# The first tile of a gated two-branch layer: x laid out block by block, the first weight in halves, constants and table loads ahead of it

## What was changed

- The host lays x out so that each block [128 channels x 512 positions] is contiguous in memory. Before, each channel's row held its four blocks' positions side by side: a block's transfer took 2 KB of every 8 KB, a whole tile 8 KB rows; now a whole tile is 2 KB rows.
- The taus, Wn2 and bn2 ride in the tensor `vecs` instead of in three small ones: one transfer of constants in place of four.
- x block 0 is issued on ScalarE's queue. The subject weight's block 0 comes in two halves of 256 columns, the right one first. ScalarE copies right half, block column 1, and, once the identity has been added, block column 0; the matmuls of each of the first three blocks take output blocks in the order 2, 3, 1, 0.
- VectorE sets a zero tile for the warm-ups (12 instead of 14), works the small constants first, and makes the high part of x block 0. ScalarE does the exponentials and the dummy Gelu, each of which brings its table load, ahead of the first weight.
- The first read of an id goes without its bounds. The high and low parts of soma weight block 2 move behind those of y.

```diff
--- before.py
+++ after.py
@@ -48,18 +48,20 @@
 QUADS = 4
 QP = P // QUADS
 LOW_AT = QP
-WARM_UPS = 14
+WARM_UPS = 12
 PAIR = 2
 
 
 V_BG, V_BSOMA, V_BTEMP, V_BN1, V_BLEND = 0, 4, 8, 12, 13
 V_BETA = V_BLEND + 8
-V_COLS = 25
-
 S_COLS = 1 + D
-
-
-def build(nc, x_t, ids, w_subj, b_subj, w_g, w_n1, w_n2, w_soma, w_temp, w_out, vecs, scal, bn_2, gamma, beta, out):
+V_SCAL = V_BETA + 4
+V_WN2 = V_SCAL + S_COLS
+V_BN2 = V_WN2 + D
+V_COLS = V_BN2 + 1
+
+
+def build(nc, x_t, ids, w_subj, b_subj, w_g, w_n1, w_soma, w_temp, w_out, vecs, gamma, beta, out):
     mod_dram = nc.dram_tensor("mod_rows", (D * N,), F32).ap()
     out_v = out.rearrange("b (t j p) e -> (b t) j p e", p=P, j=KT)
 
@@ -103,11 +105,8 @@
         vec = sb("vec", [P, V_COLS])
         half_b = sb("half_b", [P, V_BN1])
         bsubj = sb("bsubj", [P, BATCH, KT])
-        w2raw = sb("w2raw", [P, D])
         w2wide = sb("w2wide", [P, P])
         unused = sb("unused", [P, 1])
-        sca = sb("sca", [P, S_COLS])
-        bn2 = sb("bn2", [D, 1])
         half_bn2 = sb("half_bn2", [D, 1])
         decay = sb("decay", [P, 1 + D])
         exps = sb("exps", [P, 1 + D])
@@ -139,6 +138,9 @@
         late_in = [sem(f"late_in{k}") for k in range(KT)]
         ident_zero, ident_done = sem("ident_zero"), sem("ident_done")
         diag_done = sem("diag_done")
+        warm_zero = sem("warm_zero")
+        w0_part = sem("w0_part")
+        w0_right = sem("w0_right")
         w_hi, w_lo = sem("w_hi"), sem("w_lo")
         w1_hi, w1_lo = sem("w1_hi"), sem("w1_lo")
         n2_hi, n2_done = sem("n2_hi"), sem("n2_done")
@@ -215,12 +217,8 @@
         def _(sp):
             sp.dma_start(idt[:], ids).then_inc(ids_in, 16)
 
-            def load_x0(c):
-                sp.dma_start(xraw[:, c], x_t[0, :, c]).then_inc(x0_in[c], 16)
-
-            load_x0(0)
             sp.wait_ge(ids_in, 16)
-            sid = [sp.value_load(idt[0:1, 0:1], min_val=0, max_val=w_subj.shape[0] - 1)]
+            sid = [sp.value_load(idt[0:1, 0:1])]
 
             def load_weight(i):
                 src, k, _, _ = slices[i]
@@ -228,10 +226,12 @@
                 buf, landed, _ = staged(i)
                 sp.dma_start(buf, rows_k).then_inc(landed, 16)
 
-            for k in range(KT):
+            w0_rows = w_subj[bass.ds(sid[0], 1), 0].rearrange("s p e -> p (s e)")
+            sp.dma_start(stage[0][:, 2 * P:], w0_rows[:, 2 * P:]).then_inc(w0_right, 16)
+            sp.dma_start(stage[0][:, :2 * P], w0_rows[:, :2 * P]).then_inc(stage_in[0], 16)
+            for k in range(1, KT):
+                sp.dma_start(xraw[:, k], x_t[0, k]).then_inc(x0_in[k], 16)
                 load_weight(k)
-                if k + 1 < KT:
-                    load_x0(k + 1)
             load_weight(AT_N1)
             sid.append(sp.value_load(idt[0:1, 1:2], min_val=0, max_val=w_subj.shape[0] - 1))
             for b in range(BATCH):
@@ -242,7 +242,7 @@
                     sp.wait_ge(w_lo, i - SLOTS + 1)
                 load_weight(i)
             sp.wait_ge(xl, KT)
-            sp.dma_start(xraw[:], x_t[1]).then_inc(x_in, 16)
+            sp.dma_start(xraw[:], x_t[1].rearrange("k p t -> p k t")).then_inc(x_in, 16)
             for i in range(AT_TEMP, AT_OUT):
                 sp.wait_ge(w_lo, AT_TEMP if i == AT_OUT - 1 else i - SLOTS + 1)
                 load_weight(i)
@@ -251,7 +251,7 @@
 
             def load_x(n):
                 sp.wait_ge(xl, n * KT)
-                sp.dma_start(xraw[:], x_t[bass.ds(n, 1)].rearrange("a p k t -> p (a k) t")).then_inc(x_in, 16)
+                sp.dma_start(xraw[:], x_t[bass.ds(n, 1)].rearrange("a k p t -> p (a k) t")).then_inc(x_in, 16)
 
             def store(n, rows=KT):
                 for j in range(rows):
@@ -331,9 +331,14 @@
             def first_subject_layer():
 
                 for k in range(KT - 1):
-                    pe.wait_ge(w_hi, AT_L0 + k + 1)
                     pe.wait_ge(xl, k + 1)
-                    for o in range(KT):
+                    if k == 0:
+                        pe.wait_ge(w0_part, 1)
+                    for o in (2, 3, 1, 0):
+                        if k == 0 and o == 1:
+                            pe.wait_ge(w0_part, 2)
+                        if o == (2 if k else 0):
+                            pe.wait_ge(w_hi, AT_L0 + k + 1)
                         pe.matmul(psB[:, o], cols(wl0, k, o)[HI], xs_sgs[:, k, HI], start=k == 0, stop=False)
                         pe.matmul(psB[:, o], cols(wl0, k, o)[HI], xs_sgs[:, k, LO], start=False, stop=False)
                     weights(AT_L0 + k + 1)
@@ -565,9 +570,9 @@
                 last_output_layer(n)
 
 
-            pe.wait_ge(ident_done, 1)
+            pe.wait_ge(warm_zero, 1)
             for _ in range(WARM_UPS):
-                pe.matmul(psA[:, 0, 0:P], ident[:], ident[:], start=True, stop=True)
+                pe.matmul(psA[:, 0, 0:P], w2wide[:], w2wide[:], start=True, stop=True)
             first_subject_layer()
             weights(AT_N1 + 1)
             hidden(0, psA[:, 3])
@@ -585,9 +590,7 @@
         @block.scalar
         def _(act):
             act.dma_start(vec[:], vecs).then_inc(small_in, 16)
-            act.dma_start(sca[:], scal.partition_broadcast(P)).then_inc(small_in, 16)
-            act.dma_start(w2raw[:], w_n2).then_inc(small_in, 16)
-            act.dma_start(bn2[:], bn_2).then_inc(small_in, 16)
+            act.dma_start(xraw[:, 0], x_t[0, 0]).then_inc(x0_in[0], 16)
 
             def split_weight(i):
                 buf, landed, count = staged(i)
@@ -813,22 +816,30 @@
                 act.wait_ge(x0_in[k], 16)
                 act.activation(xs_sgs[:, k, HI], xraw[:, k], ACT.Copy).then_inc(xh, 1)
 
-            high_x0(0)
+            act.wait_ge(exp_ready, 1)
+            act.activation(exps[:], vec[:, V_SCAL:V_SCAL + S_COLS], ACT.Exp).then_inc(exp_done, 1)
+            act.activation(bexp[:], bexp[:], ACT.Exp).then_inc(exp_done, 1)
+
+            act.activation(unused[:], vec[:, V_SCAL:V_SCAL + 1], ACT.Gelu)
+            act.wait_ge(w0_right, 16)
+            act.activation(wl0[:, 0, HI, 2 * P:], stage[0][:, 2 * P:], ACT.Copy).then_inc(w0_part, 1)
+            act.wait_ge(stage_in[0], 16)
+            act.activation(wl0[:, 0, HI, P:2 * P], stage[0][:, P:2 * P], ACT.Copy).then_inc(w0_part, 1)
             for k in range(KT):
-                split_weight(k)
+                if k == 0:
+                    act.wait_ge(diag_done, 1)
+                    act.activation(wl0[:, 0, HI, 0:P], stage[0][:, 0:P], ACT.Copy).then_inc(w_hi, 1)
+                else:
+                    split_weight(k)
                 if k + 1 < KT:
                     high_x0(k + 1)
-                if k == KT - 2:
-                    act.wait_ge(exp_ready, 1)
-                    act.activation(exps[:], sca[:], ACT.Exp).then_inc(exp_done, 1)
-                    act.activation(bexp[:], bexp[:], ACT.Exp).then_inc(exp_done, 1)
-
-                    act.activation(unused[:], sca[:, 0:1], ACT.Gelu)
-            for i in range(AT_N1, AT_SOMA + 3):
+            split_weight(AT_N1)
+            for i in range(AT_SOMA, AT_SOMA + 2):
                 split_weight(i)
             act.wait_ge(bsubj_in, 16 * BATCH)
             high_y0()
-            split_weight(AT_SOMA + 3)
+            for i in range(AT_SOMA + 2, AT_SOMA + 4):
+                split_weight(i)
             full_y0()
             split_weight(AT_G)
             hidden(0, psA[:, 3])
@@ -918,19 +929,18 @@
 
             def small_constants():
                 dve.memset(ctx_last[:], 0.0)
-                dve.memset(w2wide[:], 0.0)
                 link(dve.memset(tr_last[:], 0.0))
-                dve.wait_ge(small_in, 16 * 4)
+                dve.wait_ge(small_in, 16)
                 bl = [vec[:, V_BLEND + d * KT:V_BLEND + (d + 1) * KT] for d in range(D)]
                 link(dve.tensor_tensor(bmax[:], bl[0], bl[1], ALU.max))
                 for d in range(D):
                     m = dve.tensor_tensor(bexp[:, d], bl[d], bmax[:], ALU.subtract)
                 m.then_inc(exp_ready, 1)
-                dve.tensor_scalar(half_bn2[:], bn2[:], 0.5, None, ALU.mult)
+                dve.tensor_scalar(half_bn2[:], vec[0:D, V_BN2:V_BN2 + 1], 0.5, None, ALU.mult)
                 dve.tensor_scalar(half_b[:], vec[:, 0:V_BN1], 0.5, None, ALU.mult).then_inc(setup, 1)
 
             def decays_and_blend():
-                link(dve.tensor_copy(w2wide[:, 0:D], w2raw[:]))
+                link(dve.tensor_copy(w2wide[:, 0:D], vec[:, V_WN2:V_WN2 + D]))
                 dve.tensor_copy(wn2[:, 1], w2wide[:])
                 dve.tensor_copy(wn2[:, 0], w2wide[:]).then_inc(n2_hi, 1)
                 dve.wait_ge(n2_hi, 1)
@@ -1195,19 +1205,27 @@
                 last_soma_gate(n)
                 norm(n, last=True)
 
+            dve.memset(w2wide[:], 0.0).then_inc(warm_zero, 1)
+            small_constants()
+            dve.wait_ge(x0_in[0], 16)
+            dve.tensor_copy(xs_sgs[:, 0, HI], xraw[:, 0]).then_inc(xh, 1)
```

(25 more changed lines are left out.)

## What the kernel has to compute

```python
x = x + einsum('bnh,boh->bno', x, W_subj[ids]) + b_subj[ids]          # subject layer, 512 x 512 per batch row
# the second layer, on that x (E = 512, D = 2 traces)
ctx    = causal_ema(x, tau_ctx)
gated  = x * sigmoid(concat([x, ctx]) @ Wg.T + bg)
h1     = gelu(x @ Wn1.T + bn1)                                         # 128 wide
mod    = 0.5 + sigmoid(h1 @ Wn2.T + bn2)                               # D wide
traces = [causal_ema(gated * mod[..., d:d+1], tau_raws[d]) for d in range(D)]
temporal = sum_d softmax(blend, 0)[d] * traces[d]
gate   = sigmoid(temporal @ Wtemp.T + btemp)
soma   = gelu(x @ Wsoma.T + bsoma)
out    = x + layernorm((soma * gate) @ Wout.T) * gamma + beta
```

## Baseline

| | |
|---|---|
| median of 3 runs | 563.39 us (563.34 to 563.53) |
| the profiled execution | 563.32 us, its span 561.2 us |
| PE busy | 554.1 us, 99% |
| DVE busy | 490.3 us, 87% |
| ACT busy | 220.8 us, 39% |
| POOL busy | 76.7 us, 14% |
| mean granted TensorE clock | 0.998 |

### One profiled run, no edit

How to read it: one execution, slowest core, us unless ns; L and a number is a source line. 1 busy time by engine, 2 the same in 40 slices (tenths; PEclk the granted TensorE clock), 3 DMA queues, 4 the chain that set the end, 5 groups by cost and what they waited for, 6 DMA issues and landing times.

```text
span 561.2 us, 7029 instructions
## 1 busy us (share of the span) xinstructions
PE 554.1 (99%) x2444; PEld 458.3 (82%) x2444; DVE 490.3 (87%) x746; ACT 220.8 (39%) x366; POOL 76.7 (14%) x100
## 2 busy tenths in 40 slices
PE   8999999999999999999999999999999999999996
PEld 7788888888788888888888888888888888888884
DVE  4899999798898988889898997979979799799967
ACT  5981644323633144341454216341172422633240
POOL 0000014100150004200042000520005100061002
PEclk9999999999999999999999999999999999999999
DMA  7743120413004300143002230031400311005102
GB/s 242 257 128 107 37 76 0 134 21 111 0 20 132 85 27 0 75 150 77 36 1 75 77 112 1 0 114 37 112 0 0 114 37 39 0 1 150 39 0 75
DMA packets 30094, 37.86 MB, mean 67 GB/s; under 512 B 3046, under 2 KB 19686, under 8 KB 29174
## 3 DMA queue, kind: packets, MB, share of 16 engines
q1 hardware_dynamic: 29490, 37.40, 22.2%
q10 hardware_dynamic: 580, 0.15, 0.1%
HBM read 20.73 MB, written 8.42 MB: 52 GB/s over the span
## 4 chain that ended last, share of the span: by engine, by line
PE 83%; DVE 8%; issue 4%; ACT 3%; DMA 1%; POOL 0%; SPq 0%; DVEq 0%; POOLq 0%; ACTq 0%
PE psA L318 12%; PE psA L320 12%; PE psA L319 12%; PE psB L318 11%; PE psB L320 11%; PE psB L319 11%; PE psA L489 4%; PE psA L490 4%; PE psA L493 4%; DVE tr L985 2%; DVE cts L907 1%; PE psA L570 1%; ACT ys L625 1%; DVE tr L1043 1%; ACT y L624 1%
## 5 line engine op out<-in xcount | busy, mean ns | idle before, releaser
L871 POOL TENSOR_TENSOR res<-res,beta_b 128x512 f32<-128x512 f32 x28 | 51.3, 1863 | 386.7 <-DVE xs_sgs L907 386.7
L1043 DVE TENSOR_TENSOR_SCAN tr<-decay,tr_last,tr 128x512 f32<-128x512 f32 x64 | 78.5, 1268 | 0.0
L684 ACT ACTIVATE cts<-tr 128x512 fp32r<-128x512 f32 x32 | 20.3, 635 | 98.7 <-DVE tr L1050 98.5
L907 DVE TENSOR_TENSOR cts<-tr,cts 128x512 fp32r<-128x512 f32 x64 | 50.7, 793 | 5.8 <-ACT cts L684 5.8
L985 DVE TENSOR_TENSOR_SCAN tr<-decay,ctx_last,y 128x512 f32<-128x512 f32 x32 | 53.4, 1710 | 0.0
L707 ACT ACTIVATE th<-psA,half_b 128x512 f32<-128x512 f32 x24 | 16.5, 689 | 80.8 <-PE psA L320 80.8
L904 DVE SCALAR_TENSOR_TENSOR tr<-th,blend,mod 128x512 f32<-128x512 f32 x64 | 45.3, 749 | 1.1
L318 PE MATMUL psB<-xs_sgs,wl 128*128 128x512 f32 x116 | 45.3, 390 | 0.0
L320 PE MATMUL psB<-xs_sgs,wl 128*128 128x512 f32 x116 | 45.1, 389 | 0.0
L319 PE MATMUL psB<-xs_sgs,wl 128*128 128x512 f32 x116 | 45.1, 389 | 0.0
L489 PE MATMUL psA<-wout,xs_sgs 128*128 128x512 f32 x112 | 43.7, 390 | 0.1
(11 more groups left out here) (183 smaller groups left out, 1253.2 us busy)
## 6 DMA issues: line engine op xcount, KB each, us to landing
res<-normed SPq DMA_DIRECT2D x64, 128.0 KB, 2.7
out<-res SPq DMA_DIRECT2D x31, 256.0 KB, 2.0
xraw<-in_x_t SPq DMA_DIRECT2D x7, 1024.0 KB, 5.0
mod<-mod_rows SPq DMA_DIRECT2D x8, 512.0 KB, 3.7
xraw<-in_x_t SPq DMA_DIRECT2D x4, 256.0 KB, 5.0
res<-in_w_subj SPq DMA_DIRECT2D x4, 256.0 KB, 5.1
res<-in_w_g SPq DMA_DIRECT2D x4, 256.0 KB, 3.7
res<-in_w_temp SPq DMA_DIRECT2D x4, 256.0 KB, 3.1
```

The lines of the kernel that those rows point to most:

```text
L684: act.activation(cts[:, tr_slot(c), HI], tr0[:, c % 2], ACT.Copy).then_inc(bl_hi, 1)
L871: pool.tensor_tensor(res[:, j], res[:, j], beta_b[:], ALU.add).then_inc(res_beta, 1)
L907: return dve.tensor_tensor(dst, a, bits(hi), ALU.subtract)
L1043: dve.tensor_tensor_scan(buf, decay[:, 1 + d:2 + d].to_broadcast([P, N]), buf, tr_last[:, d, c:c + 1], ALU.mult, ALU.add).then_inc(trace, 1)
```

## A guess before measuring

The prediction took TensorE to set the time, with its start waiting for the first weight's chain: 563.39 - 1.2 = 562.19 us, less up to 0.15 of idle, gave 562.1 us, range 561.4 to 562.9.

## Measured

Run time stayed within half a per cent, down by 0.24%.

The changed kernel takes 562.16 us (median of 22 executions, 561.40 to 562.99), the kernel before 563.50 beside it (22, 563.14 to 563.94): ratio 0.9976, interval 0.9970 to 0.9982, 1.34 us less. The profiled execution of the changed kernel took 562.99 us with a span of 560.8, so it is the slowest of its 22.

A forecast was written before the change was run, and what follows sets the result against it.

The forecast's parts named there:

- Nothing is changed in the matmuls, so only the start or gaps can move: TensorE, whole kernel: every real matmul stays, so the change can only move the start, or open or close gaps.
- ScalarE becomes the gate of the start: Start of the first tile: ScalarE's steps through the half copy end at about 5.6 us, first matmul near 5.7.
- 1.2 us saved at the start: TensorE's first real matmul, at 6.89 us before, comes near 5.7: 1.2 us saved.
- The 0.15 us idle before 20 us goes too: TensorE up to 20 us: most of its 0.15 us idle should go, taking up to 0.15 us off.
- Blocks 1 to 3 come as much earlier: x in the first tile: a condition of the gain; contiguous blocks should land faster, block 3's copy no longer behind the table load.
- VectorE's margin covers 1.3 us: Later work: TensorE never waited for VectorE from 40 to 60 us, so its margin was expected to cover 1.3 us.
- The reordered first tile may put VectorE behind: First tile: VectorE falls behind with nothing to spare; with late x pieces 565 us; slower by over 0.2% had chance 0.07.
- 2 KB pieces may land late: Each tile: x in 2 KB instead of 8 KB pieces lands late; with VectorE behind 565 us; slower chance 0.07.

## Looking back

### Why the time fell, and where the prediction was right and wrong

**The main cause.** The new layout of x gives most of the gain. With the layout as the only edit to the kernel before, the time fell by 0.97 us (ratio 0.9985, interval 0.9976 to 0.9994); with everything but the layout, nothing that can be told was left (0.9997, 0.9988 to 1.0006); all together gave 1.34 us (0.9976). The blocks of x land sooner (the 256 KB block on ScalarE's queue 2.6 us after its issue where the old layout took 3.7; in the kernel before, the median of four blocks went from 5.0 to 3.8), so TensorE's first layer has no gaps, and ScalarE and VectorE reach the first gate weight sooner.

Two paths carry this on, and the later one counts: TensorE's own work, and VectorE's. By executions, in us: first real matmul, TensorE at the first tile's output layer, VectorE's first gate weight, its step behind the modulation rows, TensorE at the second tile's output layer, the time between the two output layers, and the kernel's time.

| kernel | matmul | output 1 | gate weight | rows | output 2 | between | time |
|---|---|---|---|---|---|---|---|
| before | 6.89 | 78.87 | 22.46 | 111.21 | 147.60 | 68.73 | 563.32 |
| changed | 6.21 | 77.89 | 22.29 | 110.68 | 147.09 | 69.20 | 562.99 |
| changed, again | 6.21 | 78.04 | 22.45 | 110.65 | 147.05 | 69.01 | 562.85 |
| two warm-ups fewer | 5.44 | 77.18 | 21.60 | 109.08 | 145.90 | 68.72 | 561.61 |
| soma block 2 ahead of y | 5.64 | 77.19 | 21.12 | 108.44 | 145.64 | 68.45 | 561.30 |
| changed, old layout | 6.18 | 78.56 | 22.99 | 111.37 | 147.78 | 69.22 | 563.70 |
| before, new layout | 6.86 | 78.28 | 22.09 | 110.30 | 146.73 | 68.45 | 562.43 |
| changed, one more on VectorE | 5.47 | 77.11 | 21.55 | 110.22 | 146.62 | 69.51 | 562.37 |

From the second output layer to the end every execution took 415.7 to 415.9 us, so what is gained or lost is settled before it. From the first output layer to the second TensorE needs 68.45 us where nothing holds it. With the new layout alone it reached the first 0.59 us earlier than before and was not held: of the 0.87 us by which the second came earlier, 0.59 are TensorE's and 0.28 the hold that went. In the changed kernel it reached the first 0.98 us earlier and took 69.20 us to the second, so that 0.51 us arrived.

What holds it is VectorE's chain. From its first gate weight VectorE works through to its split of the third tile's x with the same few waits, for ScalarE: 81.20 us before, 81.22 after. Then SyncE issues the tile's last store, the modulation rows make their trip through memory, and 36.4 us behind VectorE's first step with them the second output layer can begin. In the two fastest executions it lies 36.8 and 37.2 us behind, and the rows do not hold it. A second place is the soma layer of the second tile, at about 94.5 us, where TensorE needs a bank that ScalarE reads behind VectorE's scan: a weight load waited 0.4 us there in the changed kernel, and with one more subtraction on VectorE TensorE idled 0.54 us there. That the kernel is held at both places is read from the traces; the added subtraction (0.7 us by the ratios) shows that VectorE's chain sets the time.

Step by step:

- *Nothing is changed in the matmuls, so only the start or gaps can move.* Right: TensorE's busy time is 554.1 and 554.0 us.
- *ScalarE becomes the gate of the start, at about 5.6 us, the first real matmul near 5.7.* Wrong. ScalarE's half copy ended at 5.29 us, sooner than my estimate of 5.6 (the constants were there at 2.49, where I had taken 2.8), and the warm-ups, which the prediction left out, ran until about 6.2. With two fewer the first real matmul came at 5.44, and the kernel took 561.61 us where the changed one beside it took 562.37.
- *1.2 us saved at the start.* Mis-sized: 0.68 us by the first real matmul in the profiled execution (6.89 to 6.21). In two kernels with the same start and the same 12 warm-ups it came at 5.64 and 5.47, so the term runs from 0.68 to 1.4 us between executions. TensorE's weight load for a warm-up took 288 to 338 ns throughout where the start came at 6.21, and down to 192 ns where it came at 5.47 to 5.64: TensorE went to its faster rate within the warm-ups there, and only about the first real matmul where that came at 6.21. The granted clock column reads 1.00 in all of these stretches and does not show it. The Trainium skill, "TensorE: Matmul & The Clock Gate", section "What's actually happening", has two rates, 1.2 and 2.4 GHz, and says that the point of change varies between runs; the traces agree, by the warm-ups' weight loads of 333 and 192 ns.
- *The 0.15 us idle before 20 us goes too.* Right: from 5.70 to 20 us TensorE was busy 14.30 of 14.30 us.
- *Blocks 1 to 3 come as much earlier, since contiguous blocks land faster.* Right, and it carried more than I gave it: it was named as a condition of the gain, and with the layout alone it gave 0.97 of the 1.34 us.
- *VectorE's margin covers 1.3 us, since TensorE never waited for it between 40 and 60 us.* Wrong, and the step that matters. No wait between 40 and 60 us says nothing of the place where VectorE's work is next needed. In the kernel before TensorE already idled 0.12 us at 147 us; in the changed kernel it came to the first tile's output layer 0.98 us earlier and to the second's only 0.51. One subtraction more on VectorE at 40 us, where TensorE waits for nothing, cost 0.7 us by the ratios (0.9988 against 0.9976, with intervals that overlap a little).
- *The reordered first tile may put VectorE behind.* It was my strongest way to a slower kernel, and it was half right: soma block 2 behind y cost VectorE's chain 0.53 us; with it put back ahead of y the kernel took 561.53 us where the changed one took 562.37, part of it by an earlier start that the order did not bring. It ate part of the gain and did not turn it.
- *2 KB pieces may land late.* They do land later, 5.6 us in place of 5.0 for 1 MB, and no engine waits for them.

The forecast 562.1 us stood 0.06 us from the median, but by a sum that named the wrong path: the start gave 0.68 to 1.4 us between executions, TensorE's lead did not reach the end whole, since VectorE's chain held it, and most of what did reach it is owed to the landing of x. That the number was met so closely is luck.

**What stays open.** Behind VectorE's work and ahead of the trip of the modulation rows stands SyncE's fourth store, and its issue took a very different time: 1.43 us in the kernel before, 1.19 after, 0.88 with the new layout alone, 0.38 in the two fastest. The critical chain of the kernel before (start, us, what):

```profile
103.90 1.43 SPq L259
...
105.38 1.63 DMA mod_rows<-mod_row
...
107.11 3.73 DMA mod<-mod_rows
```

and of the changed one:

```profile
103.76 1.19 SPq L259
...
105.00 1.64 DMA mod_rows<-mod_row
...
106.74 3.57 DMA mod<-mod_rows
```

So a chain 0.15 us earlier (VectorE's split of x at 103.66 and 103.51) became 0.53 us at the rows. In the second trace of the changed kernel VectorE was not earlier at all (103.67), and the rows came 0.56 us earlier. With the new layout alone VectorE was 0.36 us earlier and the rows 0.91. So most of what the rows gained arose in this stretch. The kernel before, with the longest issue of all, is one trace: whether the new layout shortens the issue or that one happened to be long is not shown. The layout was also changed for all tiles together, so its part in the first tile's blocks and its part in the later 1 MB loads were not told apart. The Trainium skill, "Perfetto Trace Analysis", section "DMA Instruction — HWDGE (DVE, Sync)", says that the profiler's span of such an issue holds the wait for the descriptor generator's lock as well as its use. What would hold the lock then no trace here shows, and it was not tried. How much of the 1.34 us of the median is this, and how much the early starts of other executions, is not settled: both profiled executions of the changed kernel began their first real matmul late (6.21 us), at 562.99 and 562.85 us.

### What to carry to other kernels

When one engine is busy all the time and another nearly so, follow the second one's unbroken run to the next places where the first needs it, and look for even 0.1 us of idle there: they decide how much of a gain made at the start arrives. Give warm-up work only what fills the time until the operands are there, and recount it when they come sooner: two matmuls too many cost 0.76 us here, by the medians. And moving work behind a step that feeds the critical chain costs its length even where both engines idled just before (ScalarE 1.60 us, VectorE 1.43 us here).

### What the runs showed of the hardware that I had not expected

- A block of 128 rows of 2 KB, contiguous in memory, landed 2.6 to 2.8 us after its issue on ScalarE's queue; out of rows of 8 KB it took 3.7 us, with the same pieces of 2 KB.
- The rate of TensorE's warm-ups rose at different moments in executions of the same first 40 us, and moved the first real matmul between 5.47 and 6.21 us.
- SyncE's issue of the same store took from 0.38 to 1.43 us.
